# Two wide attentions rebuilt as one continuous stream of units each, in place of groups of heads

### What is the reference?

```python
# L1_xattn: 16 heads of 64 over 512 context rows of width 192 (x: 4 x 512 x 256)
q = x @ Wq
k = context @ Wk
v = context @ Wv
...
sim = jnp.einsum('bhid,bhjd->bhij', q, k) * SCALE
attn = jax.nn.softmax(sim, axis=-1)
out = jnp.einsum('bhij,bhjd->bhid', attn, v)
out = out.transpose(0, 2, 1, 3).reshape(B, Nq, INNER_DIM)
return out @ Wo + bo
# L2_xattn: 8 heads of 64 over 512 + 64 + 512 rows
prompt_ctx = jnp.broadcast_to(prompt @ w_prompt, (b, NUM_PROMPT, TCD))
img_ctx = x @ w_img
ctx = jnp.concatenate([context, prompt_ctx, img_ctx], axis=1)
k = ctx @ w_k
v = ctx @ w_v
...
return out @ w_out + b_out
# the eight sublayers; xn is x after a layer norm without weights
x = x + L0_xattn(xn, ctx_768); x = x + L0_ffn(xn)
x = x + L1_xattn(xn, ctx_768); x = x + L1_ffn(xn)
x = x + L2_xattn(xn, ctx_768); x = x + L2_ffn(xn)
x = x + L3_xattn(xn, ctx_768); x = x + L3_ffn(xn)
```

### Which lines change?

The shared function is cut into one for each attention. A packet is two heads (8 units): its q, k and v are projected, kept and split during the units of the packet before, one item to a slot, and all these items share a ring of PSUM banks with the transposes. ScalarE and VectorE keep and split an item one slot after TensorE has made it. ScalarE now writes the high part of k into one half of the partitions only; a DMA copies it into the other half. The values are projected for two heads at a time, in pieces of 128 columns, and not for all heads of a group in pieces of 512 (L1) or 256 (L2). The output projection of four packets is spread over slots of the following ones. The loops over batches are unrolled.

In L2 the main scores (1024 keys) of two units alternate in four banks. The scores against the 64 prompt keys are made once for each packet, for all 8 units, copied to SBUF, and their maxima taken in one instruction; each unit then has one small VectorE instruction that joins the two maxima, a second exp (64 keys) with a sum of its own, and one that adds the two sums. The last, half-filled tile of 128 keys is padded with zeros and transposed for two units into one bank.

```diff
--- before.py
+++ after.py
-def many_head_attention(nc, k, heads, head_dim, wq, wk, wv, wo, bo, bq=None, bk=None, bv=None,
-                        prompt=None, w_prompt=None, w_img=None, results=None):
...
+def wide_head_attention(nc, k, wq, wk, wv, wo, bo, results):
...
+    CHUNKS = heads // 2
+    P_UNITS = 2 * BT
+    UNITS, PACKETS = BATCH * heads * BT, BATCH * CHUNKS
+    GROUP = 4
+    S_SETS, T_BANKS, O_BANKS = 3, [3, 4, 5], [6, 7]
+    NT = len(T_BANKS)
+    PROBS, PAIR, LAG = 5, 2, 5
+    MIX_LAG = LAG + PAIR + 3
+    TURNED = 4
+    QK_SETS, V_SETS, O_SETS = 2, 3, 6
+    OUT_AT = GROUP * P_UNITS + MIX_LAG + 2
+    def extras(i):
+        found = []
+        if i == -1:
+            found += [("q", 0), ("k", 0)]
+        if i == 0:
+            found += [("v", 0)]
+        n, r = divmod(i, P_UNITS)
+        if i >= 0 and r in (1, 3, 5) and n + 1 < PACKETS:
+            found.append(("qkv"[r // 2], n + 1))
+        n, r = divmod(i - OUT_AT, GROUP * P_UNITS)
+        if n >= 0 and r in range(0, 2 * BT, 2) and n < PACKETS // GROUP:
+            found.append(("out", BT * n + r // 2))
+        return found
+    SLOTS = range(0, OUT_AT + UNITS - GROUP * P_UNITS + 2 * BT + 1)
+    at = {}
+    for i in range(-1, SLOTS.stop):
+        if 0 <= i - LAG < UNITS:
+            at["turn", i - LAG] = len(at)
+        for item in extras(i):
+            at[item] = len(at)
...
+            for n in range(PACKETS):
+                sp.wait_ge(qk_hi, 2 * n + 2)
+                for dst, r in halves(k_hi, n):
+                    sp.dma_start(dst[P - r.stop:P - r.start, :].bitcast(F32), dst[r, :].bitcast(F32))\
+                      .then_inc(k_doubled[n % QK_SETS], 16)
...
+            def ring_bank(item):
+                if at[item] >= NT:
+                    pe.wait_ge(ring_free, at[item] - NT + 1)
+                return bank_of(item)
...
+            def project_v(n):
+                b, m, bank = n // CHUNKS, n % CHUNKS, ring_bank(("v", n))
+                for t in range(BT):
+                    key = b * SEQ + t * P
+                    for c in range(CC):
+                        mm = pe.matmul(k.ps[:, bank, t * P:(t + 1) * P], k.ctxT[:, c, key:key + P],
+                                       wv_sb[:, c, m * P:(m + 1) * P], start=c == 0, stop=c == CC - 1)
+                mm.then_inc(v_done, 1)
...
+            def scores(u):
+                h, q, packet = u // BT % (2 * QK_SETS), u % BT, u // P_UNITS
+                if u % P_UNITS == 0:
+                    pe.wait_ge(ring_free, taken(("k", packet)))
+                    pe.wait_ge(k_doubled[packet % QK_SETS], 32 * (packet // QK_SETS + 1))
+                if u >= S_SETS:
+                    pe.wait_ge(exped, u - S_SETS + 1)
+                tokens = slice(q * P, (q + 1) * P)
+                pe.matmul(k.ps[:, u % S_SETS, :], q_both[:, h, tokens], k_hi[:, h, :], start=True, stop=False)
+                pe.matmul(k.ps[:, u % S_SETS, :], q_both[:, h, tokens], k_lo[:, h, :], start=False, stop=True).then_inc(scored, 1)
...
+            for item in extras(-1):
+                project(item)
+            for i in SLOTS:
+                if 0 <= i - LAG < UNITS:
+                    turn(i - LAG)
+                if i < UNITS:
+                    scores(i)
+                if 0 <= i - MIX_LAG < UNITS:
+                    mix((i - MIX_LAG) // PAIR, (i - MIX_LAG) % PAIR)
+                for item in extras(i):
+                    project(item)
...
+            for i in SLOTS:
+                j = i - MIX_LAG - 1
+                if 0 <= j < UNITS and (j + 1) % BT == 0:
+                    merge(j // BT)
+                for item in extras(i - 1):
+                    keep(item)
+                if 1 <= i <= UNITS:
+                    exp(i - 1)
+                if 0 <= i - LAG < UNITS:
+                    keep_turned(i - LAG)
...
+            for i in SLOTS:
+                j = i - MIX_LAG - 1
+                if 0 <= j < UNITS and (j + 1) % BT == 0:
+                    add_parts(j // BT)
+                if i == 0:
+                    for item in extras(-1):
+                        take(item)
+                if i < UNITS:
+                    maximum(i)
+                if 0 <= i - 2 < UNITS:
+                    invert(i - 2)
+                for item in extras(i - 1) if i else ():
+                    take(item)
+                if 0 <= i - LAG < UNITS:
+                    keep_low(i - LAG)
+def image_attention(nc, k, wq, wk, wv, wo, bo, prompt, w_prompt, w_img, results):
...
+    T_BANKS = [4, 5, 6, 7]
+    NT = len(T_BANKS)
+    TILES_OF = {"A": range(0, 4), "B": range(4, 8), "C": range(8, 9)}
+    PROBS, PAIR, LAG = 4, 2, 3
+    MIX_LAG = LAG + PAIR
+    TURNED = 2
+    QK_SETS, V_SETS, O_SETS = 2, 2, 5
+    V_TILES = [range(0, 4), range(4, 8), range(8, 9)]
+    OUT_AT = GROUP * P_UNITS + MIX_LAG + 4
+    def extras(i):
+        if i == -1:
+            return [("own", 0), ("own", 1), ("q", 0), ("k2", 0), ("k0", 0), ("k1", 0), ("sp", 0)]
+        found = []
+        if i in (0, 1, 2):
+            found.append((f"v{i}", 0))
+        n, r = divmod(i, P_UNITS)
+        if r == 0 and 0 < n < PACKETS:
+            found.append(("v2", n))
+        if n + 1 < PACKETS:
+            next_batch = (n + 1) % CHUNKS == 0
+            batch = (n + 1) // CHUNKS
+            found += {0: [("q", n + 1)],
+                      1: [("own", 2 * batch)] * next_batch,
+                      2: [("k2", n + 1)] + [("own", 2 * batch + 1)] * next_batch,
+                      3: [("k0", n + 1)], 4: [("k1", n + 1)], 5: [("sp", n + 1)],
+                      6: [("v0", n + 1)], 7: [("v1", n + 1)]}[r]
+        n, r = divmod(i - OUT_AT, GROUP * P_UNITS)
+        if n >= 0 and r < BT and n < PACKETS // GROUP:
+            found.append(("out", BT * n + r))
+        return found
...
+        def row_of(u):
+            return flat_banks[:, u % 2 * MAIN:(u % 2 + 1) * MAIN]
...
+            for n in range(PACKETS):
+                sp.wait_ge(qk_hi, 4 * n + 4)
+                for dst, r in halves(k_hi, n):
+                    sp.dma_start(dst[P - r.stop:P - r.start, :].bitcast(F32), dst[r, :].bitcast(F32))\
+                      .then_inc(k_doubled[n % QK_SETS], 16)
...
+            def prompt_rows(n):
+                pe.wait_ge(ring_free, taken(("k1", n)))
+                pe.wait_ge(k_doubled[n % QK_SETS], 32 * (n // QK_SETS + 1))
+                item = own_place(("sp", n))
+                for i in range(P_UNITS):
+                    h, tokens = 2 * (n % QK_SETS) + i // BT, slice(i % BT * P, (i % BT + 1) * P)
+                    out = k.ps[:, bank_of(item), i * PROMPT:(i + 1) * PROMPT]
+                    pe.matmul(out, q_both[:, h, tokens], k_hi[:, h, MAIN:], start=True, stop=False)
+                    mm = pe.matmul(out, q_both[:, h, tokens], k_lo[:, h, MAIN:], start=False, stop=True)
+                mm.then_inc(prompt_scored, 1)
+            def scores(u):
+                h, q = u // BT % (2 * QK_SETS), u % BT
+                if u >= 2:
+                    pe.wait_ge(exped, u - 1)
+                tokens = slice(q * P, (q + 1) * P)
+                for part in range(2):
+                    out, keys = k.ps[:, 2 * (u % 2) + part, :], slice(part * SEQ, (part + 1) * SEQ)
+                    pe.matmul(out, q_both[:, h, tokens], k_hi[:, h, keys], start=True, stop=False)
+                    mm = pe.matmul(out, q_both[:, h, tokens], k_lo[:, h, keys], start=False, stop=True)
+                mm.then_inc(scored, 1)
...
+            for item in extras(-1):
+                project(item)
+            for i in SLOTS:
+                u = i - LAG
+                if 0 <= u < UNITS:
+                    turn("A", u)
+                if i < UNITS:
+                    scores(i)
+                for kind in turns_of(u)[1:] if 0 <= u < UNITS else ():
+                    turn(kind, u)
+                for item in extras(i):
+                    project(item)
+                if 0 <= i - MIX_LAG < UNITS and (i - MIX_LAG) % PAIR == 0:
+                    mix((i - MIX_LAG) // PAIR)
...
+            def exp(u):
+                act.wait_ge(maxed, u + 1)
+                if u >= PROBS:
+                    act.wait_ge(turned, turn_item("C", (u - PROBS) // 2 * 2 + 1)[0])
+                if u % P_UNITS == 0:
+                    act.wait_ge(prompt_copied, u // P_UNITS + 1)
+                bias = neg_max[:, u % 8:u % 8 + 1]
+                act.activation(probs[:, u % PROBS, MAIN:KEYS], prompt_scores[:, u // P_UNITS % 2, u % P_UNITS, :], ACT.Exp,
+                               bias=bias, accum_out=prompt_den[:, u % 8:u % 8 + 1])
+                act.activation(probs[:, u % PROBS, :MAIN], row_of(u), ACT.Exp,
+                               bias=bias, accum_out=main_den[:, u % 8:u % 8 + 1]).then_inc(exped, 1)
...
+            def with_prompt(u):
+                if u % P_UNITS == 0:
+                    dve.wait_ge(ring_free, taken(("sp", u // P_UNITS)))
```

(128 more changed lines are left out.)

761 lines of the change are left out of this document (404 added, 357 removed).

### Where does the old version spend its time?

How to read it: one execution, slowest core, us unless ns; L and a number is a source line. 1 busy time by engine, 2 the same in 40 slices (tenths; PEclk the granted TensorE clock), 3 DMA queues, 4 the chain that set the end, 5 groups by cost and what they waited for, 6 DMA issues and landing times. The chain is left out here.

```text
span 3715.4 us, 53259 instructions
## 1 busy us (share of the span) xinstructions
PE 2907.3 (78%) x16820; PEld 2383.7 (64%) x16828; DVE 2427.3 (65%) x5057; ACT 1864.1 (50%) x3657; POOL 1202.9 (32%) x1118
## 2 busy tenths in 40 slices
PE   7739993989899954999388888888834774899946
PEld 4529993666677744999266665666633664688843
DVE  4437775776777753776465555556666444799988
ACT  1115551776777713554265555555405321788943
POOL 0055554322222225554522111112202443544510
PEclk9859996999999967999699899999955887999978
DMA  3034543000000005453200000000003332433110
GB/s 124 0 127 153 167 147 101 4 5 2 6 5 1 1 18 168 156 164 102 76 1 5 1 5 1 5 1 1 6 19 109 94 77 56 103 69 69 35 35 23
DMA packets 155839, 208.38 MB, mean 56 GB/s; under 512 B 21200, under 2 KB 123848, under 8 KB 155616
## 3 DMA queue, kind: packets, MB, share of 16 engines
q1 hardware_dynamic: 128928, 166.17, 15.0%
q0 software_dynamic: 12288, 25.31, 2.8%
q10 hardware_dynamic: 14400, 14.16, 1.1%
HBM read 153.75 MB, written 48.71 MB: 54 GB/s over the span
## 5 line engine op out<-in xcount | busy, mean ns | idle before, releaser
L657 POOL TENSOR_SCALAR probs<-probs,inv 128x512 f32<-128x512 f32 (+1 forms) x384 | 328.5, 858 | 1149.2 <-DVE inv L1003 1149.2
L2090 ACT ACTIVATE banks<-banks,bias 128x384 f32<-128x384 f32 (+1 forms) x352 | 202.2, 574 | 458.2 <-PE banks L2023 457.7
L992 DVE TENSOR_TENSOR probsT_lo<-banks,probsT_hi 128x512 fp32r<-128x512 f32 (+1 forms) x640 | 372.1, 597 | 58.6 <-ACT probsT_hi L880 57.0
L880 ACT ACTIVATE probsT_hi<-banks 128x512 fp32r<-128x512 f32 (+1 forms) x640 | 330.0, 534 | 151.6 <-PE banks L751 148.7
L751 PE MATMUL banks<-ident,probs 128*128 128x128 f32 (+1 forms) x2176 | 335.8, 281 | 86.4 <-DVE probsT_lo L992 66.1
L998 DVE TENSOR_REDUCE neg_max<-banks 128x1 f32<-128x512 f32 (+1 forms) x384 | 337.1, 880 | 78.6 <-PE banks L739 66.2
L2167 DVE CAST a_hi<-banks 128x384 fp32r<-128x384 f32 (+1 forms) x352 | 203.9, 579 | 273.9 <-ACT banks L2090 270.6
L888 ACT ACTIVATE probs<-banks,neg_max 128x512 f32<-128x512 f32 (+1 forms) x384 | 329.1, 857 | 96.4 <-DVE neg_max L998 89.2
L751 PEld LDWEIGHTS banks<-ident,probs 128*128 128x128 f32 (+1 forms) x2176 | 251.0, 142 | 170.3 <-issue 140.7
L738 PE MATMUL banks<-k_hi,q_both 128*128 128x512 f32 (+1 forms) x640 | 285.4, 450 | 94.8 <-DVE k_lo L950 64.8
L2035 PE MATMUL banks<-w_hi,a_lo 128*128 128x256 f32 x1120 | 316.4, 283 | 0.0
(11 more groups left out here) (357 smaller groups left out, 7377.3 us busy)
## 6 DMA issues: line engine op xcount, KB each, us to landing
xT<-in_L_ffn_W SPq DMA_DIRECT2D x26, 1024.0 KB, 7.4
raw<-in_L_ffn_fc_w SPq DMA_DIRECT2D x18, 1024.0 KB, 6.6
xT<-in_L_ffn_fc_w SPq DMA_DIRECT2D x18, 1024.0 KB, 8.0
raw<-in_L_ffn_W SPq DMA_DIRECT2D x18, 1024.0 KB, 6.4
rows<-sorted_x SPq DMA_DIRECT2D x36, 384.0 KB, 3.2
sorted_y<-y ACTq DMA_DIRECT2D x36, 384.0 KB, 2.5
first_w<-in_L_ffn_W SPq DMA_DIRECT2D x8, 1024.0 KB, 6.5
narrow_parts<-parts SPq DMA_DIRECT2D x16, 512.0 KB, 2.8
```

Source lines behind the costliest of these rows:

```text
L657: pool.tensor_scalar(probs[:, u % UNITS % PROBS, :], probs[:, u % UNITS % PROBS, :], inv[:, u % 8:u % 8 + 1], 1.0, ALU.mult, ALU.mult).the ...
L880: act.activation(pT_hi[:rows, u // PAIR % TURNED, tiles[0]:tiles[-1] + 1, u % PAIR * P:(u % PAIR + 1) * P], k.ps[:rows, T_BANKS[(KT_N + i) ...
L992: dve.tensor_tensor(pT_lo[at], k.ps[:rows, T_BANKS[(KT_N + i) % NT], :len(tiles) * P] .rearrange("p (t q) -> p t q", q=P), pT_hi[at].bitca ...
```

### What were the times without the change?

| | |
|---|---|
| median of 3 runs | 3716.61 us (3706.73 to 3717.62) |
| the profiled execution: its own time / its span | 3716.97 us / 3715.4 us |
| PE (TensorE matmul) busy | 2907.3 us, 78% |
| DVE (VectorE) busy | 2427.3 us, 65% |
| ACT (ScalarE) busy | 1864.1 us, 50% |
| POOL (GpSimd) busy | 1202.9 us, 32% |
| mean granted TensorE clock | 0.88 of full speed |

### Faster or slower?

The kernel now needs 4.0% less time.

The kernel takes 3564.34 us (median of 4, 3561.6 to 3567.64) against 3712.96 us before: a ratio of 0.9599, with a 95% interval of 0.9581 to 0.9617, or 149 us less. The prediction was 3535 us, 3460 to 3605.

A forecast was written before the change was run, and what follows sets the result against it. The prediction took TensorE's work as the limit in both attentions, with only its gaps removable. L1 down 30 us plus L2 down 150 us, to 690 to 700, made 180 us off: 3535 us, 8 in 10 between 3460 and 3605.

The forecast's parts named there:

- TensorE bounds both stages: Both attentions: TensorE's work sets the limit, busy 609 of 663.5 us in L1 and 712 of 850 us in L2.
- a stream can only remove its gaps: Both attentions: streaming cannot remove TensorE's work, only its idle gaps, such as 8 of 55 us in an L1 transition.
- L1 would fall by 30 us: L1 attention stage: streaming was expected to shorten it by 30 us.
- a floor near 640 us: L1 attention: lower limit near 640 us, less the inflation of modelled ends, with smaller value pieces adding work.
- The smaller value pieces: L1: 64 matmuls at 0.17 us, 11 us against 7.13, adding 30 us over 8 groups; L2: some 25 us.
- L2 has some 650 us of work for TensorE: L2 attention: 712 us, partly at a lowered clock, plus some 25 us for value pieces, gives roughly 650 us.
- The wait of the prompt's scores for the DMA: L2, 16 packets: prompt's scores wait for ScalarE's copies and the k DMA; 4 us each, partly hidden, 40 us.
- fuller work lifts the clock: L2: part of TensorE's 712 us ran at a lowered clock, which fuller work should raise; transitions had 0.87.
- the 190 us forecast: L2 attention: the gain forecast without the DMA wait; with 40 us for that wait, L2 was to fall by 150.
- Sum: 180 us off, 3535 us: Whole kernel: 30 us off L1 plus 150 us off L2 makes 180 us off, ending at 3535 us.
- The way to the slower side: Whole kernel near 3750 us: DMA wait 8 us a packet (130 us), L1 60 us slower, L2 only clock gain; slower 0.04.

### Why was the prediction right about the size, and where its steps were off?

**What made the kernel faster.** Two attentions were cut into a stream in which the next heads' projections run inside the current units. Without two costs that it brought itself, the change was worth 291 us in the two stages (665.1 to 592.6 us in L1, 864.6 to 645.7 us in L2, each in the best kernel that was run); the two costs took 139 us back. The largest part of the gain that a run singled out, and so the main measured cause, is that the pipeline of scores, exp, transposes and value products is no longer drained and refilled between groups of heads. Putting the drain alone back into schedules of the new kind (10 empty slots after 32 units in L1, 5 after 16 in L2) made the L1 stage 30.1 us longer (592.6 to 622.7 us) and the L2 stage 72.6 us longer (645.7 to 718.3 us), 103 us together; at such a border of L2 TensorE was idle for 6 us and its clock behind it 0.68. The old L2 was no better at its borders: at one of them its trace has TensorE idle for 11 us, waiting for transpose banks, for the last split of k and for the first exp. Moving the second copy of k's high part from ScalarE to a DMA adds to that: with ScalarE's copies put back into the drained schedules L1 grew by 14.1 and L2 by 28.7 us. (In the changed kernel as it stands the DMA was a net loss: with ScalarE's copies put back there, the kernel took 3545.42 us, 19 us less, since L2 was then rid of the wait told below.) What the old stages had beyond that, 117.6 us in L2 and 28.3 us in L1, is half of the gain and was not separated by a run. The trace before has TensorE waiting 57.5 us of 700 us in front of transposes for one of two banks, where the new ring has four, and 28.5 us, up to 4.1 us each time, in front of a group's first scores for the last split of k. That these waits are the rest is argued, not shown.

**What ate part of it.** Against these gains the changed kernel lost 105 us to one wait that it brought itself, and 34 us to another. In L2 the prompt's scores of a packet stood right behind the last k, and had to wait for the DMA that doubles k, issued only after ScalarE's copy: TensorE stood for 3.94 us in each packet, and worked for about 7 us afterwards at a clock of 0.5. With the prompt's scores one slot later, in exchange with a value piece, and nothing else changed, L2 fell from 750.6 to 645.7 us; 55 us of this were idle time and 50 us were the same 4064 matmuls at a clock of 0.99 instead of 0.92. In L1 the items of a packet, one to a slot, share three banks with the transposes; with q and k of four packets made in one burst L1 fell from 626.3 to 592.6 us, with TensorE idle for 10 us instead of 29. That the shared banks are what it waited for is read from its waits (15.9 us in 480 us, for VectorE's splits of q and k); no run gave it more banks.

**Step by step.**

- *TensorE bounds both stages, and a stream can only remove its gaps.* The first half is right: in the best L1 and L2 that were run TensorE was busy for 582 of 592.5 and 623 of 645.5 us. The second is not: its busy time fell too, from 610 to 582 us in L1 and from 724 to 623 us in L2, with more matmuls, at a mean clock that rose from 0.97 to 1.00 and from 0.92 to 0.99.
- *L1 would fall by 30 us, from a floor near 640 us.* It fell by 38.8 us, so the size was about right, but the floor was too high: the run with bursts of q and k took 592.6 us, with TensorE busy for 582 us, for the same units. The mean clock of 0.97 before stands for some 18 of the 610 us (an estimate, 3%); what the other 10 us and more were, no run shows. The smaller value pieces were mis-sized: 0.17 us for one of 128 columns was the estimate, 0.127 us was measured (400 in 50.7 us). A group's 64 pieces cost 8.1 us, not 11, against 7.1 us for the 16 large ones before, so 8 us in the stage and not 30.
- *L2 has some 650 us of work for TensorE.* The size was near: TensorE was busy for 623 us, and the stage took 645.7 us, once the wait was gone. The working does not give it: 712 us at a mean clock of 0.93 would be some 662 us at the full clock, and 25 us for smaller value pieces makes 687 us (an estimate). Two errors cancelled, and that is luck: the value pieces cost next to nothing (busy for 72.3 us before, 73.7 us after), and the busy time fell by more than the clock accounts for.
- *The wait of the prompt's scores for the DMA, 4 us a packet, partly hidden, 40 us.* This is the step that failed. The length was right (3.94 us), but little of it was hidden (55 us of idle time in 16 packets), and its consequence was left out: the clock fell after each wait, which cost 50 us more. The term was 105 us, not 40. The forecast had counted on the opposite, that fuller work lifts the clock; it stayed at 0.92. This is why L2 gained 114.0 us and not 150, although all else in it gave 29 us more than the 190 us forecast. The Trainium skill, on the page "TensorE: Matmul & The Clock Gate", section "HAM oscillation — how this bites in real kernels", describes a kernel in which each wait for a DMA makes the next piece of work start at the low clock again; the trace here agrees, with 0.50 behind the 3.94 us.
- *Sum: 180 us off, 3535 us.* Measured 149 us off, 3564 us; of the 31 us between them, the wait in L2 took 65 us more than allowed and the rest of the program 3.5 us; the rest of L2 gave 29 us more and L1 9 us more. That the time came so near is partly that these errors have opposite signs.
- *The way to the slower side.* It asked for 8 us of DMA wait in a packet and a slower L1. The wait with its clock cost 6.6 us a packet (105 us in 16), so this half nearly came; L2 could afford it only because the rest of the change gave more than forecast: 218.9 us without the wait (864.6 to 645.7 us), where the forecast had 190.

**What the experiments corrected in the explanation.** The first explanation of L1's gain was that spreading q and k over slots removes the gaps at the borders. Putting them back into bursts made the kernel 35 us faster, so it was wrong: the spreading costs, and the undrained pipeline pays. It was also wrong that ScalarE's slack hides its second copy of k in L1. With that copy back in the stream L1 grew by 26.4 us, although ScalarE was busy for only 485 of 652.5 us, because TensorE's wait for the bank of the split k rose from 5.5 to 21.1 us in 480 us. In the same run L2, rid of the DMA, became 44.1 us faster.

### What carries over to other kernels?

In a stream, keep the pipeline filled over the borders first; this is where the largest measured part of the time was. Then look at what each new item makes the bound engine wait for: an item that needs a DMA's data belongs a whole slot behind its issue, and a short ring of banks makes one slot's copy and split a wait of TensorE, whatever slack ScalarE has on average. Price a wait of TensorE by its length plus the slow work behind it, here 3.94 us that cost 6.6 us. The Trainium skill says on the page "DMA: Bandwidth & Descriptors", section "Rules for kernel authors", to issue a DMA early and wait on its semaphore late; moving the wait by one slot was worth 105 us here.

### What did the runs show of the hardware?

A copy within SBUF from 64 partitions to the other 64 took 2.3 us for 128 KB and 3.6 us for 272 KB from issue to landing (medians, two such copies issued one behind the other). The clock of TensorE was granted at 0.50 shortly after a gap of 3.94 us and came back to 1.00 within 10 us of renewed work; behind a drained border of L2, with five gaps of 0.45 to 2.04 us between some work, it also fell, to a mean of 0.68 over 10 us. An fp32 matmul instruction with 128 columns took 0.127 us from one to the next where one with 512 columns took 0.45 us, so cutting a projection into four cost only 14% more (8.1 against 7.1 us for a group; an fp32 matmul of the program stands as two instructions in the trace, and these times are those of one).
